# 16-bit offsets, three rows of the last norm on GpSimd, and an earlier residual add in the first norm

### What does this kernel compute?

```python
for _ in range(3):
    e = relu(concat([h[src], h[dst]]) @ Wm1 + bm1) @ Wm2 + bm2
    m = segment_sum(e, dst, n_nodes)
    h = relu(concat([h, m]) @ Wn + bn)
x = layernorm(x + h)                       # the first norm
score = K[src] * Q[dst] / sqrt(16) * Eh    # Q, K, V of x, Eh of the edges, 8 heads
s = exp(clip(sum(score, -1), -5, 5))
h = batch_norm(x + segment_sum(V[src] * s) / (segment_sum(s) + 1e-6))
h = batch_norm(h + relu(h @ W1 + b1) @ W2 + b2)
out = layernorm(x + h)                     # the last norm
```

### What was edited?

A 16-bit copy of the offsets, clamped to -1 to 384, is made once and written to a second table; the windowed form of the message steps and of the attention stage loads that copy (128 KB for each group in place of 256 KB). In the first norm VectorE adds the residual of the next block between the statistics of a block and its reciprocal. In the last norm the same is done with the first half of the next block's residual, and three of the eight rows are normalized by GpSimd. `inverse` and `minus_mean` have two buffers in both norms, and ScalarE's root waits for `shifts_ready` of the block before, not for its own normalized rows.

```diff
+            dve.tensor_scalar(near_offsets[0:G, :], offsets[0:G, :], -1.0, float(WINDOW), ALU.max,
+                              ALU.min).then_inc(near_ready, 1)
...
-    sp.dma_start(offsets[b][:, :], g.offset_table[bass.ds(i * 2 * GROUP + b * GROUP, GROUP)]
+    sp.dma_start(offsets[b][:, :], table[bass.ds(i * 2 * GROUP + b * GROUP, GROUP)]
                  .partition_broadcast(P)).then_inc(s["offsets_loaded"][b], 16)
...
+        near_offsets = [sb(f"near_offsets{b}", [P, GROUP], I16) for b in range(2)]
...
-                        find_target_rows(g, s, dve, runs, i + 1, b, offsets, target_row)
+                        find_target_rows(g, s, dve, runs, i + 1, b, near_offsets, target_row)
...
 # the first norm (finish_messages)
-            def body(n, i, b, last, kept):
+            def add_residual(n, i, b, last, kept):
                 dve.wait_ge(s["sums_loaded"][b], i * 16 + 16)
...
                 dve.wait_ge(s["normed"][b], i)
                 dve.scalar_tensor_tensor(out=total[b][:, :], in0=sums_in[b][:, :], scalar=0.0,
                                          in1=block_of(g, kept, n, x_in[b]),
                                          op0=ALU.max, op1=ALU.add).then_inc(s["residual_added"][b], 1)
...
+            def body(n, i, b, then):
+                measure_rows(n, i, b)
+                if then:
+                    add_residual(*then)
+                find_shifts(n, b)
...
-                act.wait_ge(s["normed"][1 - b], i + b)
+                act.wait_ge(s["shifts_ready"], n)
                 act.activation(root[:, :, :], row_moments[:, :, 1:2], ACT.Sqrt,
...
 # the last norm (finish_output)
+        ACT_ROWS = 5
...
-                for r in range(ROWS):
+                for r in range(ACT_ROWS):
                     row = slice(r * D, (r + 1) * D)
                     last_row = act.activation(rows_out[b][:, row], total[b][:, row], ACT.Identity,
...
+            def add_residual(n, i, b, h):
+                if h == 0:
+                    dve.wait_ge(s["z_turned"], n + 1)
+                    dve.wait_ge(s["x1_loaded"][b], i * 16 + 16)
+
+                    dve.wait_ge(s["normed"][b], i)
+                    dve.wait_ge(s["rest_normed"][b], i)
+                cols = slice(h * HALF, (h + 1) * HALF)
+                return dve.tensor_tensor(total[b][:, cols], ps_turn[h][:, :], x1_in[b][:, cols], ALU.add)
+
+            def body(n, i, b, then):
+                add_residual(n, i, b, 1).then_inc(s["residual_added"][b], 1)
+                dve.wait_ge(s["residual_added"][b], i + 1)
                 dve.wait_ge(s["shifts_ready"], n)
...
                 row_statistics(g, dve, s, total[b], stats, row_moments, n)
+                if then:
+                    add_residual(*then, 0)
                 dve.wait_ge(s["rooted"], n + 1)
...
             def store(n, i, b, last):
+                pool.wait_ge(s["shifts_ready"], n + 1)
+
+                pool.wait_ge(s["out_stored"][b], i * 16)
+                gate(g, pool)
+                for r in range(ACT_ROWS, ROWS):
+                    row = slice(r * D, (r + 1) * D)
+                    last_row = pool.tensor_scalar(rows_out[b][:, row], total[b][:, row], inverse[b][:, r, :],
+                                                  minus_mean[b][:, r, :], ALU.mult, ALU.add)
+                last_row.then_inc(s["rest_normed"][b], 1)
+                pool.wait_ge(s["rest_normed"][b], i + 1)
                 pool.wait_ge(s["normed"][b], i + 1)
```

More of the change, by code:

```diff
@@ L31 @@
 I32 = mybir.dt.int32
+I16 = mybir.dt.int16
 ALU = mybir.AluOpType
@@ L159, in __init__ @@
         self.offset_table = dram("offset_table", (self.EP,))
+        self.near_table = dram("near_table", (self.EP,), I16)
         self.base_table = dram("base_table", (self.GROUPS * TILES,), I32)
@@ L223, in setup @@
         offsets = sb("offsets", [P, GROUP])
+        near_offsets = sb("near_offsets", [P, GROUP], I16)
         beyond = sb("beyond", [P, GROUP])
@@ L246, in setup @@
         offsets_ready = sem("offsets_ready")
+        near_ready = sem("near_ready")
         offsets_written = sem("offsets_written")
@@ L306, in _ @@
                          ).then_inc(offsets_written, 16)
+            sp.wait_ge(near_ready, 1)
+            gate(g, sp)
+            sp.dma_start(g.near_table.rearrange("(g e) -> g e", e=GROUP), near_offsets[0:G, :]
+                         ).then_inc(offsets_written, 16)
             sp.wait_ge(bases_ready, 2)
@@ L313, in _ @@
             sp.dma_start(g.bases[:, :], g.base_table.rearrange("(a t) -> a t", a=1)).then_inc(bases_loaded, 16)
-            sp.wait_ge(offsets_written, 16)
+            sp.wait_ge(offsets_written, 32)
             sp.wait_ge(bases_loaded, 16)
@@ L767, in load_windows, with load_offsets @@
                      ).then_inc(s["windows_loaded"][b], 16)
-def load_offsets(g, s, sp, runs, i, b, offsets, used):
+def load_offsets(g, s, sp, runs, i, b, table, offsets, used):
     sp.wait_ge(s[used][b], i + runs)
     gate(g, sp)
-    sp.dma_start(offsets[b][:, :], g.offset_table[bass.ds(i * 2 * GROUP + b * GROUP, GROUP)]
+    sp.dma_start(offsets[b][:, :], table[bass.ds(i * 2 * GROUP + b * GROUP, GROUP)]
                  .partition_broadcast(P)).then_inc(s["offsets_loaded"][b], 16)
@@ L919, in general @@
                     for b in range(2):
-                        load_offsets(g, s, sp, runs, i, b, offsets, "same_ready")
+                        load_offsets(g, s, sp, runs, i, b, g.offset_table, offsets, "same_ready")
                         zero(i, b)
@@ L925, in windowed @@
                     for b in range(2):
-                        load_offsets(g, s, sp, runs, i, b, offsets, "target_rows_found")
+                        load_offsets(g, s, sp, runs, i, b, g.near_table, near_offsets, "target_rows_found")
                         load_windows(g, s, sp, runs, i, b, table, windows)
@@ L1162, in step @@
                     if remain > 1:
-                        find_target_rows(g, s, dve, runs, i + 1, b, offsets, target_row)
-                find_target_rows(g, s, dve, runs, 0, 0, offsets, target_row)
-                find_target_rows(g, s, dve, runs, 0, 1, offsets, target_row)
+                        find_target_rows(g, s, dve, runs, i + 1, b, near_offsets, target_row)
+                find_target_rows(g, s, dve, runs, 0, 0, near_offsets, target_row)
+                find_target_rows(g, s, dve, runs, 0, 1, near_offsets, target_row)
                 find_spread(g, s, dve, runs, 0, 0, spread, lambda: dve.wait_ge(s["combined"], runs * 2))
@@ L1249, in finish_messages @@
         root = sb("root", [P, ROWS, 1])
-        inverse = sb("inverse", [P, ROWS, 1])
-        minus_mean = sb("minus_mean", [P, ROWS, 1])
+        inverse = [sb(f"inverse{b}", [P, ROWS, 1]) for b in range(2)]
+        minus_mean = [sb(f"minus_mean{b}", [P, ROWS, 1]) for b in range(2)]
         x1 = [sb(f"x1{b}", [P, BLOCK]) for b in range(2)]
@@ L1281, in body, with measure_rows @@
                                          op0=ALU.max, op1=ALU.add).then_inc(s["residual_added"][b], 1)
+            def measure_rows(n, i, b):
                 dve.wait_ge(s["residual_added"][b], i + 1)
@@ L1285, in body, with find_shifts @@
                 row_statistics(g, dve, s, total[b], stats, row_moments, n)
+            def find_shifts(n, b):
                 dve.wait_ge(s["rooted"], n + 1)
-                dve.reciprocal(inverse[:, :, :], root[:, :, :]).then_inc(s["inverted"], 1)
+                dve.reciprocal(inverse[b][:, :, :], root[:, :, :]).then_inc(s["inverted"], 1)
                 dve.wait_ge(s["inverted"], n + 1)
-                dve.scalar_tensor_tensor(out=minus_mean[:, :, :], in0=row_moments[:, :, 0:1], scalar=-1.0,
-                                         in1=inverse[:, :, :], op0=ALU.mult,
+                dve.scalar_tensor_tensor(out=minus_mean[b][:, :, :], in0=row_moments[:, :, 0:1], scalar=-1.0,
+                                         in1=inverse[b][:, :, :], op0=ALU.mult,
                                          op1=ALU.mult).then_inc(s["shifts_ready"], 1)
-            over_early_blocks(g, dve, body)
+            def body(n, i, b, then):
[3 more added lines that the diff above has]
+                find_shifts(n, b)
+            add_residual(0, 0, 0, False, KEPT)
+            for first, end, kept in ((0, g.EARLY // 2 - 1, KEPT), (g.EARLY // 2 - 1, g.EARLY // 2, NOT_KEPT),
+                                     (g.EARLY // 2, g.BLOCKS // 2 - 1, NOT_KEPT)):
+                for i in loop(dve, first, end):
+                    body(i * 2, i, 0, (i * 2 + 1, i, 1, False, KEPT if first < g.EARLY // 2 else NOT_KEPT))
+                    body(i * 2 + 1, i, 1, (i * 2 + 2, i + 1, 0, False, kept))
+            body(g.BLOCKS - 3, g.BLOCKS // 2 - 1, 0, (g.BLOCKS - 2, g.BLOCKS // 2 - 1, 1, False, NOT_KEPT))
+            body(g.BLOCKS - 2, g.BLOCKS // 2 - 1, 1, (g.BLOCKS - 1, g.BLOCKS // 2, 0, True, NOT_KEPT))
+            body(g.BLOCKS - 1, g.BLOCKS // 2, 0, None)
         @block.scalar
```

(44 more changed lines are left out.)

### What does the profiler show before the change?

How to read it: one execution, slowest core, us unless ns; L and a number is a source line. 1 busy time by engine, 2 the same in 40 slices (tenths; PEclk the granted TensorE clock), 3 DMA queues, 4 the chain that set the end, 5 groups by cost and what they waited for, 6 DMA issues and landing times. The chain is left out here.

```text
span 5335.5 us, 118044 instructions
## 1 busy us (share of the span) xinstructions
PE 4548.2 (85%) x29424; PEld 3665.6 (69%) x29424; DVE 2939.0 (55%) x8276; ACT 1846.5 (35%) x3788; POOL 3161.2 (59%) x3430
## 2 busy tenths in 40 slices
PE   7799999987999999888999999008999998579933
PEld 7677777767777777686777777007888887544432
DVE  3354454533555555334455545675766675855577
ACT  2222222222222222232222222573444443333388
POOL 1488888832888888516888887116888887000001
PEclk9899999999999999999999999558999999989955
DMA  7799999977888888797888888577999998630357
GB/s 272 228 199 200 201 200 200 199 207 272 169 170 171 170 170 170 147 316 172 171 170 170 170 170 161 185 287 183 204 206 205 202 206 170 208 139 0 113 194 255
DMA packets 722814, 1013.90 MB, mean 190 GB/s; under 512 B 98361, under 2 KB 552470, under 8 KB 722742
## 3 DMA queue, kind: packets, MB, share of 16 engines
q0 software_dynamic: 315568, 455.80, 43.3%
q1 hardware_dynamic: 403798, 556.13, 34.8%
q10 hardware_dynamic: 3376, 1.12, 0.1%
HBM read 631.54 MB, written 381.12 MB: 190 GB/s over the span
## 5 line engine op out<-in xcount | busy, mean ns | idle before, releaser
L732 POOL DMA_DIRECT2D sums<-window_sums_m x1176 | 1082.6, 1410 | 154.1 <-issue 78.1
L664 POOL DMA_INDIRECT gathered_m<-sums,numbers_m x784 | 780.7, 996 | 261.4 <-issue 240.4
L1079 ACT COPY window_sums_m<-ps_sum_m 128x512 f32<-128x512 f32 x588 | 315.7, 589 | 1407.5 <-PE ps_sum_m L1020 1407.5
L1006 PE MATMUL ps_turn_m<-target_row_m,windows_m 128*128 128x128 f32 x4704 | 625.5, 276 | 0.0
L962 PE MATMUL ps_msg_m<-Wm2n_sb,hidden_m 128*128 128x128 f32 x4704 | 579.6, 276 | 2.7 <-issue 2.7
L1006 PEld LDWEIGHTS ps_turn_m<-target_row_m,windows_m 128*128 128x128 f32 x4704 | 576.6, 193 | 0.0
L1020 PE MATMUL ps_sum_m<-messages_m,spread_m 128*128 128x128 f32 x4704 | 573.6, 275 | 2.3 <-DVE messages_m L1134 2.3
L948 PE MATMUL ps_hidden_m<-turned_m,Wm_sb 128*128 128x512 f32 x1176 | 554.6, 594 | 0.0
L1134 DVE TENSOR_TENSOR messages_m<-ps_msg_m,bm2n_all 128x512 f32<-128x512 f32 x294 | 203.4, 692 | 635.4 <-PE ps_msg_m L962 635.4
L952 PE MATMUL ps_hidden_m<-turned_m,Wm_sb 128*128 128x512 f32 x1176 | 552.6, 592 | 0.0
L1020 PEld LDWEIGHTS ps_sum_m<-messages_m,spread_m 128*128 128x128 f32 x4704 | 548.9, 192 | 2.9 <-DVE messages_m L1134 2.9
(11 more groups left out here) (179 smaller groups left out, 7150.3 us busy)
## 6 DMA issues: line engine op xcount, KB each, us to landing
offsets_m<-offset_table SPq DMA_DIRECT2D x294, 256.0 KB
sums<-window_sums_m POOLq DMA_DIRECT2D x588, 128.0 KB
sums<-window_sums_m POOLq DMA_DIRECT2D x294, 192.0 KB
sums_in_u<-sums SPq DMA_DIRECT2D x98, 512.0 KB
sums<-new_sums_u POOLq DMA_DIRECT2D x98, 512.0 KB, 4.6
windows_m<-sums SPq DMA_DIRECT2D x392, 128.0 KB
windows_m<-sums SPq DMA_DIRECT2D x196, 192.0 KB
attn_sums<-zeros SPq DMA_DIRECT2D x99, 272.0 KB, 3.1
```

Source lines behind the costliest of these rows:

```text
L664: pool.indirect_dma_start(out=into, out_offset=None, in_=table, in_offset=bass.IndirectOffsetOnAxis(ap=index, axis=0)).then_inc(s["gathere ...
L732: pool.dma_start(window_of(table, bases[j], j), rows_in, accum_op=ALU.add).then_inc(s["scattered"][b][j], 16)
L1006: mm = pe.matmul(to, windows[b][:, FIRST[j] + c, :], target_row[b][:, FIRST[j] + c, :], start=(c == 0), stop=(c == SPANS[j] - 1))
L1079: last = act.copy(window_sums[b][:, 4 * u:4 * u + 4, :].rearrange("p c f -> p (c f)"), ps_sum[u][:, :])
```

### How fast was the old version?

| what | value |
|---|---|
| profiled execution, its own time | 5338.34 us |
| its span in the trace | 5335.5 us |
| busy: PE, DVE, ACT, POOL | 85%, 55%, 35%, 59% |
| message steps, 2400 to 3000 us: PE, POOL busy, DMA share | 580, 476 of 600 us, 0.81 |
| first norm, kept blocks, 3440 to 3480 us: DVE, ACT busy, DMA share | 32.9, 29.2 of 40 us, 0.60 |
| first norm, loaded blocks, 3540 to 3560 us: DVE, ACT busy, DMA share | 16.2, 14.7 of 20 us, 0.91 |
| attention, 4300 to 4400 us: PE, POOL busy, DMA share | 94.0, 85.0 of 100 us, 0.97 |
| last norm, kept blocks, 5140 to 5180 us: DVE, ACT busy, DMA share | 32.8, 37.3 of 40 us, 0.62 |
| last norm, loaded blocks, 5260 to 5280 us: DVE, ACT busy, DMA share | 16.4, 18.4 of 20 us, 0.93 |

### Did it help?

Faster: a run takes 0.73% less time than it did.

The changed kernel takes 5304.1 us (median of four runs, 5296.1 to 5306.1) where the kernel before takes 5341.4 us (four runs): a ratio of 0.9927, 95% interval 0.9910 to 0.9945, or 37 us less.

What follows compares the result with a forecast made beforehand. It took the first norm as bound by a ring, the last by ScalarE, then VectorE, message steps by TensorE, attention by DMA and GpSimd's issuing. Terms +14 - 18 - 6 = -10 us gave 5328 us, range 5300 to 5347.

Steps and rivals of the forecast that it cites:

- the three signs: Whole kernel: first norm slower, +14 us; last norm faster, -18 us; attention stage faster, -6 us.
- The sum: Whole kernel: +14 - 18 - 6 = -10 us, giving 5328 us.
- The first norm's ring: First norm, kept blocks: early add waits for ScalarE's rows; rows, add, reciprocal and shift, handoffs make 5.0 us a block.
- The term: First norm: 0.4 us more in 28 kept blocks, +11 us; about 0.15 us in 21 others, +3 us.
- In the last norm ScalarE is full: Last norm: ScalarE's rows 3.17, norm 1.22 and root 0.30 set 4.7 us a block; GpSimd's rows cut it to 3.5.
- the right end: Last norm after the change: VectorE becomes the limit at about 4.25 us a block; 34 blocks save 0.45 us each.
- That discount: Attention stage: GpSimd's issuing nearly fills a group's 9.2 us, so halving 256 KB, possibly 0 to 30 us, counts as -6.
- The way named to a slower kernel: GpSimd's rows slow or holding VectorE up, last norm and offsets gain nothing, first norm's ring remains: 5352 us; slower 0.13.

### Why was the prediction right, and where it was not?

The main cause of the 37 us is the last norm: 235.0 us before, 207.0 after. It needed both of its parts, three of eight rows normalized by GpSimd and half of the next block's residual added while ScalarE takes the root. With GpSimd's rows but not the early half add it took 228.0 us, with the early half add but not the rows 223.7. The second cause is the bytes of the offset loads, 13 us in the attention stage; the first norm lost 10 us against them.

- **The direction and the three signs held.** The prediction had the first norm slower by 14 us, the last norm faster by 18, the attention stage faster by 6, in all 10 us less. Measured were +10.0, -28.0 and -13.4. The sum was short by 27 us, and 5304.1 us lies only 4 us inside the stated range of 5300 to 5347: the signs held, the sizes did not, and two of the three errors, in the last norm and in the attention stage, went the same way.
- **The first norm's ring was read rightly.** The early add overwrites the buffer that ScalarE is still normalizing, so ScalarE's rows (3.18 us), the add (1.23), the reciprocal and the shift form a ring, in which each waits for the one before and the next rows for the shift. It was forecast at 5.0 us a block against 4.6; the kept adds came every 4.99 us, before every 4.71. Shown twice: with only the add put back behind the reciprocal the first norm took 227.9 us, and with the early add kept but ScalarE's rows cut from 3.18 to 2.35 us the ring opened and a kept block took 4.20 us. The term was 4 us too large, because a kept block took 4.71 us before and not 4.6, and a loaded one lost 0.08 us (4.85 to 4.93) and not 0.15.
- **"In the last norm ScalarE is full" was the step that failed.** It added up rows 3.17, norm 1.22 and root 0.30 to 4.7 us a block. But these instructions overlap: the norm starts 0.2 us after a root of 0.3. The trace before says it outright: ScalarE's root waited for VectorE's aggregate in each of 16 blocks, 0.34 us each. VectorE's chain of 4.75 us, with its wait for the root, was the limit, and ScalarE's own work lay right under it, about 4.4 us (74.62 of 80 us busy); with the half add alone, ScalarE is the limit and a kept block takes 4.48 us. So the early half add removes the first limit, GpSimd's rows the second. The prediction took ScalarE for the first limit and VectorE for the second, the reverse, and still had the right end, VectorE's own work: it was right there in part by luck, since both parts were in the change.
- **That end was mis-sized.** VectorE's block was put at 4.25 us, though its terms (adds 1.29, statistics 1.65, aggregate 0.8, reciprocal and shift 0.47) add up to 4.21, and took 4.10 (the norms of 28 kept blocks start from 5077.0 to 5187.7 us, before from 5082.1 to 5210.3, 4.75 us). One part of the rest is an overlap: the half add starts 0.08 us before the aggregate ends. 34 kept blocks gave 0.65 us each in place of 0.45, about 22 us. The loaded blocks gave 0.34 in place of 0.2 (4.95 to 4.61), while the DMA share over these blocks rose from 0.90 to 0.95 and ScalarE's waits for loaded rows from 1.2 to 7.9 us; whether the DMA alone holds them now was not tested.
- **The attention stage gained by the bytes, more than forecast.** The forecast took 6 us, since GpSimd's issuing nearly fills a group of 512 edges; it gave 13. With 16-bit numbers stored twice, so that rows of 2 KB are loaded again, the stage took 887.3 us and the kernel 5350.7 against 5349.4 us before, so nothing but the bytes brought the gain. VectorE does not compare 16-bit numbers faster: the comparisons of 128 x 128 took 303 ns before and 299 ns with them, those of 128 x 256 370 and 388 ns. The Trainium skill, DMA: Bandwidth & Descriptors, section "Issuing engines are not separate DMA queues", says that transfers started by different engines run on the same 16 DMA engines and interleave; the trace is in line with it, as TensorE's wait for gathered rows that GpSimd issues was 50 us in 800 us of the stage with offset loads of 128 KB issued by SyncE and 61 us with 256 KB (49 us in the changed kernel, 55 before). That discount was right in kind: 128 KB less in a group that moves 1.9 MB, 7% of its bytes, gave 0.14 us of 9.03, 1.5%. In 800 us of the stage GpSimd was busy 677 us before and 691 after, and nearly all of the rest lies in gaps of about 0.3 us before its gathers, 106 and 108 us, which the change left. What it removed was idle time before GpSimd's adds, 17.1 us before and 4.3 after, about 0.14 us a group. That GpSimd now holds the stage fits these rows; no run took its issuing away, so it is not shown.
- **The way named to a slower kernel did not come.** It was that GpSimd's rows are slow or hold VectorE up. A row took 439 ns, three of them 1.30 us of a block of 4.10, and VectorE's statistics stayed at 278 ns a row (279 before), its half adds at 672 (686). The Trainium skill, GPSIMD Engine Reference, section "Specifications", says that GpSimd shares its SBUF interfaces with VectorE and that VectorE instructions with two SBUF inputs, among others, contend with it. Here the half add reads one input from PSUM and the statistics read one tensor, and no contention shows in these rows.

### What carries over to other kernels?

When two engines hand a block back and forth, look who waits for whom in every turn before calling one of them full: a sum of instruction times overstated ScalarE, whose instructions overlap, at 4.7 us a block in place of 4.4, and the list of waits showed the limit directly. Two limits that lie within a few tenths of a microsecond have to be moved together; here the kernel with only one of the two parts gave 7 or 11 us in the last norm, that with both 28. An operation moved ahead to fill a wait also needs its buffer earlier: the same move paid in the last norm, where the rows end in time, and cost 10 us in the first, where it had to wait for the rows that still read that buffer. With that one add put back the first norm took 227.9 us in place of 240.2.

### What did the runs show of the hardware?

GpSimd multiplied and added a row of 128 x 128 with two scalars per partition in 437 to 451 ns (147 rows), no slower than the 478 ns that ScalarE's instruction takes, though ScalarE's overlap and five of them took 2.02 us, where GpSimd's three took 1.31. Loads of 128 rows of 2 KB cost the attention stage 13 us more than loads of 128 rows of 1 KB, with as many rows: in a stage where the DMA share is 0.95 to 0.97 the bytes of rows this short still counted. In the message steps, where the share is about 0.8, the same halving gave nothing that can be read.
